# Capsule routing and scoring: plain sums moved from TensorE to VectorE, bias and attention in one matmul, more score products inside the routing bodies

**Profile.** How to read it: one execution, slowest core, us unless ns; L and a number is a source line. 1 busy time by engine, 2 the same in 40 slices (tenths; PEclk the granted TensorE clock), 3 DMA queues, 4 the chain that set the end, 5 groups by cost and what they waited for, 6 DMA issues and landing times.

```text
span 2602.8 us, 55597 instructions
## 1 busy us (share of the span) xinstructions
PE 2421.0 (93%) x22570; PEld 1382.2 (53%) x22570; DVE 1034.8 (40%) x3272; ACT 1178.8 (45%) x2210; POOL 1524.9 (59%) x1609
## 2 busy tenths in 40 slices
PE   3666679999999999999999999999999999999998
PEld 2445555655665566566666566656666543333332
DVE  2444444444444455554445455445445520000000
ACT  1111124444444444444444444444444456666665
POOL 7777777777777777777777777777777000000000
PEclk9777789999999999999999999999999999999999
DMA  4111159998889888878887777777777689999999
GB/s 149 53 53 54 54 199 355 354 368 321 286 297 360 321 296 292 293 276 283 295 291 279 261 257 260 268 260 256 268 244 254 227 321 341 352 352 369 362 413 398
DMA packets 219213, 715.47 MB, mean 275 GB/s; under 512 B 44496, under 2 KB 44624, under 8 KB 218960
## 3 DMA queue, kind: packets, MB, share of 16 engines
q1 hardware_dynamic: 167760, 606.97, 62.9%
q0 software_dynamic: 51200, 104.96, 13.2%
HBM read 302.15 MB, written 409.60 MB: 273 GB/s over the span
## 4 chain that ended last, share of the span: by engine, by line
PE 83%; POOL 11%; issue 4%; DMA 1%; DVE 0%; ACT 0%; SPq 0%; ACTq 0%
PE sc_ps L360 54%; POOL emb L345 11%; PE et_ps L376 6%; PE l_ps L417 6%; PE a_ps L401 6%; PE a_ps L386 3%; PE a_ps L462 2%; PE a_ps L474 2%; PE a_ps L405 1%; PE a_ps L459 1%; PE b_ps L491 1%; PE b_ps L468 1%; PE b_ps L480 1%; DMA tab<-table_t 1%; PE a_ps L390 0%
## 5 line engine op out<-in xcount | busy, mean ns | idle before, releaser
L345 POOL DMA_INDIRECT emb<-table,idx x1600 | 1524.0, 952 | 488.8 <-issue 487.4
L360 PE MATMUL sc_ps<-tab,final_t 128*128 128x512 f32 x3136 | 1514.5, 608 | 5.3 <-ACT stage L520 4.9
L520 ACT ACTIVATE stage<-sc_ps 128x512 f32<-128x512 f32 x1568 | 931.6, 595 | 908.2 <-PE sc_ps L360 904.8
L360 PEld LDWEIGHTS sc_ps<-tab,final_t 128*128 128x128 f32 x3136 | 514.8, 189 | 651.5 <-ACT stage L520 402.3
L536 ACT ACTIVATE emb_t<-et_ps 128x512 f32<-128x512 f32 (+1 forms) x448 | 242.8, 548 | 366.3 <-PE et_ps L376 366.3
L376 PEld LDWEIGHTS et_ps<-const,emb 128*128 128x128 f32 x1600 | 193.7, 142 | 211.5 <-issue 190.0
L376 PE MATMUL et_ps<-const,emb 128*128 128x128 f32 x1600 | 253.0, 278 | 47.0 <-DMA emb<-table,idx 28.7
L401 PE MATMUL a_ps<-emb,cpad 128*32 128x129 f32 x6144 | 201.6, 277 | 13.4 <-issue 12.4
L417 PE MATMUL l_ps<-emb_t,q_pads 128*8 128x192 f32 x4096 | 204.5, 343 | 0.0
L401 PEld LDWEIGHTS a_ps<-emb,cpad 128*32 128x32 f32 x6144 | 177.4, 112 | 19.5 <-issue 15.9
L598 DVE COPY sums<-a_ps 128x260 f32<-128x260 f32 x66 | 28.3, 428 | 367.7 <-PE a_ps L405 328.8
(11 more groups left out here) (80 smaller groups left out, 1407.4 us busy)
## 6 DMA issues: line engine op xcount, KB each, us to landing
scores<-stage SPq DMA_DIRECT2D x776, 512.0 KB
tab<-table_t SPq DMA_DIRECT2D x371, 512.0 KB
emb<-table,idx POOLq DMA_INDIRECT x1600, 4.4
scores<-stage SPq DMA_DIRECT2D x8, 336.0 KB
tab<-table_t SPq DMA_DIRECT2D x3, 336.0 KB
idx<-index SPq DMA_DIRECT2D x1, 787.5 KB, 4.5
const<-consts SPq DMA_DIRECT2D x1, 330.0 KB, 5.1
w_sb<-w SPq DMA_DIRECT2D x1, 256.0 KB, 5.3
```

The source lines that it names most:

```text
L345: pool.indirect_dma_start(emb[b][:, t, 0:HID], None, table, bass.IndirectOffsetOnAxis(ap=idx[:, f, t:t + 1], axis=0),).then_inc(gathered[b ...
L360: nc.tensor.matmul(sc_ps[n % 2][:, 0:cols(q, c)], final_t[:, m * P:(m + 1) * P], tab[u % RING][:, c * COLS:c * COLS + cols(q, c)], start=T ...
L520: nc.scalar.activation(stage[store % STAGES][:, c * COLS:c * COLS + cols(q, c)], sc_ps[n % 2][:, 0:cols(q, c)], ACT.Copy).then_inc(copied, 1)
```

**Timings so far.**

| | before |
|---|---|
| time, median of 3 runs (lowest to highest) | 2611.22 us (2608.36 to 2616.97) |
| profiled execution's own time | 2604.58 us |
| its span | 2602.8 us |
| TensorE matmul busy | 2421.0 us, 93% |
| VectorE busy | 1034.8 us, 40% |
| ScalarE busy | 1178.8 us, 45% |
| GpSimd busy | 1524.9 us, 59% |
| DMA moved | 715.47 MB, mean 275 GB/s |
| DMA share from 1300 to 1800 us | 0.77 |
| chain that ended last | TensorE 83%, GpSimd 11%, issue 4%, DMA 1% |

**Computes.**

```python
mask = (seq != 0).astype(jnp.float32)
item_emb = lut[seq]
u = item_emb @ s_w + s_b
u = u.reshape(b, s, K, HIDDEN).transpose(0, 2, 1, 3)          # K = 4, HIDDEN = 128
capsule_b = jnp.zeros((b, K, s), dtype=jnp.float32)
for _ in range(3):
    capsule_b = jnp.where(mask[:, None, :] == 0, -10000.0, capsule_b)
    c = jax.nn.softmax(capsule_b, axis=1)
    sv = jnp.einsum('bks,bksd->bkd', c, u)
    v = squash(sv)
    capsule_b = capsule_b + jnp.einsum('bksd,bkd->bks', u, v)
last_item = lut[seq[:, -1]]
w = jax.nn.softmax(jnp.einsum('bd,bkd->bk', last_item, v), axis=-1)
final = jnp.einsum('bk,bkd->bd', w, v)
score = final @ emb_table.T
```

**Patch.**

- The plain sums (28 matmuls of a body) leave TensorE. VectorE forms them by reductions of the transposed rows, one for each chunk (`plain_chunk`): five chunks of the next group at the end of a body, two late ones inside `take_sums`.
- The three small matmuls for the bias (`row_out`, and two for `beta_out`) and the one for the attention (`att_out`) become one matmul of 192 columns by ones (`terms_out`); VectorE picks the bias terms out of it with four small operations (`own_quad`, `beta`, `beta24`).
- The sums are turned by one transpose, not two. The two late chunks stand directly behind the sums.
- `emb_t` is laid out tile by tile, in two buffers, not three; the ring of table pieces has 12, not 9; the attention's final step and the mask come behind the shares.
- A body has 19 products in bodies 10 to 17 and 22 to 25, and 22 in 18 to 21 and from 26 on. So 1196 products lie in the bodies, where it was 56 x 19 = 1064, and 372 in the tail, where it was 504. The new `PASSES` load 452 table pieces, where it was 374; 98 of them belong to the tail's products before and after.

```diff
-EMBS, EMB_TS, LASTS = 4, 3, 4
+EMBS, EMB_TS, LASTS = 4, 2, 4
...
-        emb_t = [sb(f"emb_t{b}", [P, QUADS, QITEMS]) for b in range(EMB_TS)]
+        emb_t = [sb(f"emb_t{b}", [P, TILES, P]) for b in range(EMB_TS)]
...
-        row_out = b_ps[:, 0:K]
-        att_out = b_ps[:, 64:64 + K * GROUP].rearrange("p (k x) -> p k x", k=K)
-        beta_out = b_ps[:, 256:256 + 5 * SK].rearrange("p (r y) -> p r y", y=SK)
+        terms_out = b_ps[:, 0:K * XS]
+        bias_out = terms_out[:, 0:SK * LX].rearrange("p (c j r) -> p c j r", j=QUADS, r=4)
+        att_out = terms_out[:, SK * LX:K * XS].rearrange("p (k x) -> p k x", k=K)
...
 PIECE, COLS = 1024, 512
 SPLITS = PIECE // COLS
 NPIECE = -(-ITEMS // PIECE)
-RING, STAGES = 9, 8
-FIRST_SCORE = 10
-FILL = (1, 2, 2, 8, 2, 4)
+RING, STAGES = 12, 8
+GAPS = 6
+FILLS = (
+    (10, (1, 3, 2, 8, 1, 4)),
+    (18, (1, 3, 2, 8, 2, 6)),
+    (22, (1, 3, 2, 8, 1, 4)),
+    (26, (1, 3, 2, 8, 2, 6)),
+)
 EXP_AT = 2
 FRONT_LATE = 5
 PASSES = (
     ((0,), 0, 76),
     ((0, 1), 76, 98),
-    ((1,), 0, 32),
-    ((1, 2), 32, 70),
-    ((1, 2, 3), 70, 76),
-    ((2, 3), 0, 29),
-    ((2, 3, 4), 29, 32),
-    ((2, 3, 4), 76, 98),
-    ((3, 4), 32, 33),
-    ((3, 4, 5), 33, 58),
-    ((3, 4, 5, 6), 58, 70),
-    ((4, 5, 6), 0, 10),
-    ((4, 5, 6, 7), 10, 29),
-    ((4, 5, 6, 7), 70, 76),
-    ((5, 6, 7), 29, 33),
-    ((5, 6, 7), 76, 98),
-    ((6, 7), 33, 58),
-    ((7,), 0, 10),
-    ((7,), 58, 70),
+    ((1,), 0, 38),
+    ((1, 2), 38, 76),
+    ((2,), 0, 12),
+    ((2, 3), 12, 38),
+    ((2, 3), 76, 94),
+    ((2, 3, 4), 94, 98),
+    ((3, 4), 0, 12),
+    ((3, 4), 38, 64),
+    ((3, 4, 5), 64, 76),
+    ((4, 5), 12, 38),
+    ((4, 5, 6), 76, 77),
+    ((5, 6), 0, 12),
+    ((5, 6), 38, 64),
+    ((5, 6), 94, 98),
+    ((4, 5, 6), 77, 78),
+    ((4, 5, 6, 7), 78, 94),
+    ((6, 7), 12, 38),
+    ((6, 7), 64, 76),
+    ((7,), 0, 12),
+    ((7,), 38, 64),
+    ((7,), 76, 78),
+    ((7,), 94, 98),
 )
-PER_BODY = sum(FILL)
-IN_BODIES = (BODIES - FIRST_SCORE) * PER_BODY
+def gaps_of(i):
+    return next((gaps for first, gaps in reversed(FILLS) if i >= first), (0,) * GAPS)
+START_OF_BODY = [0]
+for body_of_start in range(BODIES):
+    START_OF_BODY.append(START_OF_BODY[-1] + sum(gaps_of(body_of_start)))
+IN_BODIES = START_OF_BODY[-1]
 def items(q):
...
                     done = nc.tensor.transpose(et_ps[use % 2][:, n * P:(n + 1) * P], emb[f % EMBS][:, t, 0:HID], ident)
                 done.then_inc(et_full, 1)
-            def plain_sums(i):
-                b = i % EMBS
-                for c in range(CHUNKS):
-                    pe.wait_ge(gathered[b][c], 16 * len(chunk_tiles(c)) * (i // EMBS + 1))
-                for n in range(RUN):
-                    for r in range(4):
-                        nc.tensor.matmul(sums_out[32 * r:32 * r + 4, LANE0:LANE0 + HID], quarter,
-                                         emb[b][:, RUN * r + n, 0:HID], start=(n == 0), stop=False,
-                                         skip_group_check=True)
-                for r in range(4):
-                    done = nc.tensor.matmul(sums_out[32 * r:32 * r + 4, LANE0:LANE0 + HID], quarter24[:, r, :],
-                                            emb[b][:, LAST_TILE, 0:HID], start=False, stop=True, skip_group_check=True)
-                return done
             def weighted_sums(i, y, first):
                 b = (i - 1 - y) % EMBS
...
                     for j in range(QUADS):
                         done = nc.tensor.matmul(
                             l_ps[32 * j:32 * j + QROWS, 1, 2 * RCOLS:2 * RCOLS + QROWS],
-                            qpad[:, y, 4 * j:4 * j + 4, :].rearrange("p r c -> p (r c)"), e[:, j, 4 * RCOLS:QITEMS],
+                            qpad[:, y, 4 * j:4 * j + 4, :].rearrange("p r c -> p (r c)"), e[:, LAST_TILE, QROWS * j:QROWS * (j + 1)],
                             start=False, stop=True, skip_group_check=True)
                 return done
             def body(i):
-                first = True
-                if lane0(i):
-                    done, first = plain_sums(i), False
                 if lane2(i):
-                    done, first = weighted_sums(i, 1, first), False
+                    done = weighted_sums(i, 1, True)
                     if i - 2 + EMBS < NG:
                         done.then_inc(freed, 1)
                 if lane1(i):
-                    done = weighted_sums(i, 0, first)
-                done.then_inc(sums_done, 1)
-                gap(i, 0)
+                    done = weighted_sums(i, 0, not lane2(i))
+                if i >= 1:
+                    done.then_inc(sums_done, 1)
                 if i >= 1:
                     front(i, FRONT_LATE)
-                pe.wait_ge(sums_ready, i + 1)
-                nc.tensor.transpose(turned[:, 0:P], sums[:, 0:P], ident)
-                nc.tensor.transpose(turned[:, P:2 * P], sums[:, LANE0:LANE0 + P], ident).then_inc(turned_done, 1)
+                gap(i, 0)
+                if i >= 1:
+                    pe.wait_ge(sums_ready, i)
+                    nc.tensor.transpose(turned, sums[:, 0:P], ident).then_inc(turned_done, 1)
+                    front(i, FRONT_LATE + 1)
                 gap(i, 1)
-                if i >= 1:
-                    front(i, FRONT_LATE + 1)
                 pe.wait_ge(pooled_ready, i + 1)
                 nc.tensor.matmul(a_ps[:, 0:K * XS], brow[:, :], spots[:, :, :, :].rearrange("p y k x -> p (y k x)"),
...
                         done = nc.tensor.matmul(q_out[:, :, k, :], wt_sb[:, k, :], v_sb[i % 2][:, 0:2, k, :],
                                                 start=True, stop=True)
                     done.then_inc(q_done, 1)
-                    done = nc.tensor.matmul(row_out, v_sb[i % 2][:, 0:2, :, :].rearrange("p y k x -> p (y k x)"), bias_sb[:, :], start=True, stop=True)
-                if lane2(i):
-                    pe.wait_ge(prod_ready, i - 1)
-                    done = nc.tensor.matmul(att_out, ones[:, :], att[:, :, :], start=True, stop=True)
-                done.then_inc(rows_done, 1)
+                pe.wait_ge(terms_ready, i + 1)
+                nc.tensor.matmul(terms_out, ones[:, :], terms[:, :], start=True, stop=True).then_inc(terms_done, 1)
                 gap(i, 4)
                 if routed(i):
...
                         pe.wait_ge(et_copied, CHUNKS * (i + 1))
                     logits(i, 0, True)
                     logits(i, 1, False).then_inc(l_done[0], 1)
-                    pe.wait_ge(bm_ready, i + 1)
-                    nc.tensor.matmul(beta_out[:, 0:4, :], to_quad, bm[:, 0:4, :], start=True, stop=False,
-                                     skip_group_check=True)
-                    nc.tensor.matmul(beta_out[:, 4, :], to_24, bm[:, 4, :], start=False, stop=True,
-                                     skip_group_check=True).then_inc(beta_done, 1)
                     logits(i, 2, True)
                     logits(i, 3, False)
                     logits_24(i).then_inc(l_done[1], 1)
...
                     act.wait_ge(l_done[1], f - EMB_TS + 2)
                 act.wait_ge(et_full, use + 1)
                 t = chunk_tiles(c)
-                nc.scalar.activation(
-                    emb_t[f % EMB_TS][:, :, QROWS * t[0]:QROWS * (t[-1] + 1)].rearrange("p j (t q) -> p t j q", q=QROWS),
-                    et_ps[use % 2][:, 0:P * len(t)].rearrange("p (t j q) -> p t j q", j=QUADS, q=QROWS),
-                    ACT.Copy).then_inc(et_copied, 1)
+                nc.scalar.activation(emb_t[f % EMB_TS][:, t[0]:t[-1] + 1, :].rearrange("p t n -> p (t n)"),
+                                     et_ps[use % 2][:, 0:P * len(t)], ACT.Copy).then_inc(et_copied, 1)
                 if c == CHUNKS - 1:
                     act.wait_ge(et_copied, use + 1)
                     if f >= LASTS:
-                        act.wait_ge(prod_ready, f - LASTS + 1)
-                    nc.scalar.activation(
-                        last_t[f % LASTS][:, :].rearrange("p (j r) -> p j r", j=QUADS),
-                        emb_t[f % EMB_TS][:, :, 4 * RCOLS + 7:QITEMS:8], ACT.Copy).then_inc(last_taken, 1)
+                        act.wait_ge(terms_ready, f - LASTS + 3)
+                    nc.scalar.activation(last_t[f % LASTS][:, :], emb_t[f % EMB_TS][:, LAST_TILE, 7:P:8],
+                                         ACT.Copy).then_inc(last_taken, 1)
             def body(i):
+                if i >= 1:
+                    copy_front(i, FRONT_LATE)
                 gap(i, 0)
                 if i >= 1:
-                    copy_front(i, FRONT_LATE)
+                    copy_front(i, FRONT_LATE + 1)
                 gap(i, 1)
-                if i >= 1:
-                    copy_front(i, FRONT_LATE + 1)
                 gap(i, 2)
                 gap(i, 3)
                 gap(i, 4)
...
             dve.wait_ge(made, MADE)
             def take_sums(i):
-                dve.wait_ge(sums_done, i + 1)
```

(143 more changed lines are left out.)

**After the run.** Change in run time: -5.0%.

The changed kernel takes 2482.65 us (median of 4 runs, 2481.66 to 2484.5), the kernel before beside it 2614.09 us: ratio 0.950, 95% interval 0.9478 to 0.9521, 131 us less. The profiled execution after took 2481.66 us.

The account below looks back on a forecast made before the run. The prediction took GpSimd's gathers and TensorE, nearly level, to pace the bodies and the DMA to hold the tail. Tail -110 us and bodies +12 us made about -98 us: 2513 us, range 2475 to 2560.

Parts of the forecast that it names:

- relief alone: Bodies: a shorter TensorE body without more products gains next to nothing, since GpSimd's gathers take 31.4 us a body.
- the relief: TensorE's bodies: plain sums 1.53 us, beta matmuls 0.54 us, second turn and small matmuls 0.25 us leave; 2.3 us a body.
- The tail: Products behind the last body, taken as held by the DMA: 132 fewer products save 110 us.
- a price per product: Products behind the last body: 132 leave at 0.98 us each, -129 us.
- a price per byte: Table pieces behind the last body: 98 loads stay, bytes fall 19% of about 494 us, -93 us.
- The bodies: 44 full bodies grow by 8 to 20 us in all, taken as +12 us; those of 19 products keep the gather's pace.
- The pace of a full body: Bodies with three more products: 31.6 to 31.9 us each, 0.2 to 0.5 us over the gather's pace.
- three products: TensorE's full bodies: three more products cost 2.6 to 2.9 us a body.
- VectorE hidden: VectorE's new work in the bodies, an estimated 5 us each, mostly fits into its idle half.
- The rival: TensorE-VectorE chain: some 2.5 us of reductions exposed in all 64 bodies, +160 us, about 2670 us; slower given 0.06.

**Why the prediction was right, and which of its terms were off.**

**The main cause.** The change saves 131 us because work that was TensorE's in the bodies went to VectorE, which was busy for only 40% of the span, and the room it left took 132 score products out of the tail; neither half does it alone. With TensorE relieved but 19 products in every body from the 10th on, as before, the kernel took 2577.5 us, 34 us less than before. With the products moved into the bodies but the plain sums left on TensorE, it took 2617.8 us, 7 us more. Together: 131 us less. In the four profiles, with the norm matmul of the last body as the border between the bodies and the tail of products behind them:

| | last norm starts | from there to the end | median time |
|---|---|---|---|
| before | 2100.3 us | 502.5 us | 2611 to 2614 us |
| relief alone | 2077.6 us | 498.2 us | 2577.5 us |
| products alone | 2223.3 us | 391.4 us | 2617.8 us |
| both (the change) | 2089.1 us | 390.8 us | 2482.7 us |

The moved products are worth 107 to 111 us of tail in either setting. What differs is what they cost in the bodies: 123 us where TensorE was full, 11.5 us where some 2.4 us a body had been cleared. (The ring of 12 pieces and the two `emb_t` buffers are in all three changed kernels and were not tried alone; nor were the parts of the relief, plain sums, fewer small matmuls and their order.) The Trainium skill, Perfetto Trace Analysis, Optimization Strategy, says that a kernel whose most-contended engine changes over time may gain by interleaving its regimes. These runs agree, on a condition: moving the products into the bodies gave +0.2% without room, and -3.7% once there was room (from 2577.5 to 2482.7 us).

**The tail: -110 us forecast, -111.7 us measured.** The size was right, the reason only half. The forecast took the tail as held by the DMA, by its share of 0.99. But the products come at 0.94 to 0.95 us each from 350 to 414 GB/s, in step with ScalarE's copies out of two PSUM buffers: TensorE's weight loads wait 230.5 us for ScalarE in the tail before, and a buffer's lap from weight load to weight load takes 1.87 us, 0.94 us a product with two. (That is read from the timeline; no run had another number of buffers.) By that pace 132 products are 124 us; about 12 us come back at the end, where ScalarE waits 30.2 us for stores. The forecast's middle between a price per product and a price per byte met the sum by luck as much as by reading.

**The bodies: +12 us forecast, -11.3 us measured.** This is the term that was mis-sized, and most of why 2513 us was too high. The pace of a full body was forecast at 0.2 to 0.5 us over the gathers' 31.4 us, 31.6 to 31.9 us, and measured at 31.56 us (mean of bodies 26 to 63). TensorE's own terms were near: three products cost 2.7 us (the commonest body with the products alone is 33.97 us, before 31.26 us) where 2.6 to 2.9 us was forecast, and the relief frees 2.4 us (33.97 to 31.53 us) where 2.3 us was. What failed is the other side of the difference: one clean body of 31.26 us was taken for the pace of before. The starts of the norms give 32.51 us a body before from body 10 to 26 (360.86 to 881.09 us) and 31.47 us from 26 to 63; after, 31.82 and 31.56 us. So the changed kernel is 4.2 us ahead at body 10, gains 11.1 us up to body 26 and gives back 4.0 us from there to the last. The bodies of before had fallen behind the gathers: the last gather (the rows of body 63) is issued at 2013 us and body 63's norm starts at 2045 us, 32 us later; after the change at 2020 and 2033 us, 14 us later; with TensorE relieved alone at 2015 and 2024 us, 10 us later. So relief alone, which the forecast called worth next to nothing since the gathers set the pace, was worth 34 us, 22.8 us of it in the bodies of the profiles.

**What the bodies of before lost.** From body 10 to 26 they took 20.0 us more than 16 clean bodies of 31.26 us. Of these, 4.5 us are one wait for gathered rows, and 9.7 us are waits of TensorE for nothing but issue inside the 84 small matmuls of the sums; up to body 63 there are 5.9 us more of them, in all 13 waits and 15.6 us, up to 2.0 us each. With 56 small matmuls in a row, after the change, there are none, and with the relief alone 1.4 us. With one product put between the plain and the weighted sums of the kernel before, they fell to 2.9 us. That ties them to the unbroken run; it brought only 4 us, as the lone product made every body 0.33 us longer.

What TensorE waited for there can be read from the instruction queue (packets, MB, share of 16 engines' span), before and after:

```profile
q8 instruction: 180, 2.95, 0.5%
```

```profile
q8 instruction: 148, 2.42, 0.4%
```

By this timing TensorE was waiting for its next instructions. The Trainium skill, Runtime: NRT & Kernel Launch, Instruction fetch mechanics, says that an engine's program is refilled in blocks of 16 KiB and that this is mostly hidden. The trace agrees: each packet has 16,384 bytes, and 131 of the 144 leave no such wait. The remaining 5.8 us from body 10 to 26 are not split further.

**VectorE hidden: right.** The rival was that some 2.5 us of its new work, guessed at 5 us a body, would stand exposed and cost 160 us. Its busy time grew by 379 us, 5.9 us for each of 64 groups. Most of that are the reductions of the full chunks, 0.686 us each, six of them 4.1 us. With them left out the time was 2481.0 us, where it is 2482.7 us with them. They fit, but just: without them VectorE waits 217.6 us for TensorE's sums, with them 14.9 us. The smaller new operations were not left out in any run.

**The rest of the distance.** The two borders account for 122.9 us, the difference of the spans (11.3 and 111.7 us). The other 8.5 us lie in which executions were profiled: before, 2604.58 us, 9.5 us under the median; after, 1.0 us under.

**What to carry to other kernels.**

Where two stages have different limits, price a move between them by what the receiving engine has free: look for its waits in that stage, and clear room first. Take an engine's pace from the distance between many bodies, not from one clean body, and see how far it lags behind the engine that feeds it; a lag that grows is time that a relief can win back even when the pace "is" the feeder's. A DMA share near 1 proves no bound: compare the pace of the work at different GB/s. Where an engine waits for nothing but issue inside a long run of small instructions, compare the ends of the waits with the packets of the instruction queue.

**What the runs showed of the hardware that was not expected.**

- The DMA share read 0.96 at 352 GB/s and 1.02 at 414 GB/s, with 0.94 and 0.95 us a product.
- A gather's issue kept its pace (954 and 958 ns busy a gather, 121 us idle in 500 us) while VectorE's busy time rose from 40% to 57% of the span and the mean DMA rate from 275 to 305 GB/s (before and after the change).
- A single 512-column product between two runs of small matmuls took 1.05 us of TensorE where it took 0.86 us among the turns (the transposes of gathered tiles).
- Inside runs of 84 small matmuls TensorE waited 13 times for nothing but issue, up to 2.0 us; each time it went on 1.1 to 1.5 us after a 16,384-byte packet of its instruction queue had ended.
